# New order tables and PSUM banks for the five engines of a gated attention and expert block

### Which function is being tuned?

```python
x   = x + tanh(g0) * attention(layernorm(x), ctx)     # x: (4, 1024, 256), ctx: (4, 154, 256), 16 heads of 16
x   = x + tanh(g1) * ffn(layernorm(x))                # 8 experts of 256 x 256, top 1

attention: q, k, v = x @ w_q.T, ctx @ w_k.T, ctx @ w_v.T
           softmax(q k^T / 4) v, then @ w_o.T
ffn:       logits = x @ router_w.T + router_b; expert = argmax; weight = max(softmax(logits))
           out = (x @ expert_w[expert].T + expert_b[expert]) * weight
```

### Which lines change?

All five order tables and the bank string are replaced; the code of the steps, their number and their sizes, the DMAs and the two groups stay as they are. The places of the steps that matter most (a number is a place in the engine's list):

```diff
 PE_STEPS = {
-    "w_turn": (2, 3, 4),
-    "x_turn": (5, 8, 22, 23, 102, 105, 107, 108, 134, 143, 167, 168, 204, 211, 276, 277),
-    "wo_turn": (7,),
-    "query": (15, 16, 47, 48, 112, 121, 125, 150, 178, 202, 273, 274, 283, 289, 329, 382),
-    "max_turn": (55, 96, 161, 207, 278, 334, 386, 443),
-    "project": (172, 177, 229, 268, 304, 320, 352, 362, 417, 446, 453, 459, 483, 485, 495, 496),
-    "rank": (406, 506),
-    "inv": (440, 447, 511, 514),
+    "w_turn": (0, 1, 2),
+    "wo_turn": (4,),
+    "x_turn": (14, 15, 16, 18, 41, 42, 127, 136, 141, 144, 201, 202, 231, 232, 257, 262),
+    "query": (20, 28, 29, 36, 73, 91, 145, 147, 168, 218, 219, 234, 327, 339, 341, 392),
+    "max_turn": (58, 105, 146, 197, 270, 306, 380, 424),
+    "project": (185, 209, 265, 292, 305, 317, 366, 388, 423, 428, 455, 459, 481, 483, 494, 495),
+    "rank": (436, 507),
+    "inv": (447, 467, 512, 515),
...
 DVE_STEPS = {
-    "stats1": (1, 2, 14, 66, 75, 81, 110, 145),
-    "wop": (5,),
-    "recip": (71, 77, 104, 111, 146, 162, 179, 206, 222, 238, 257, 282, 291, 299, 307, 314),
-    "norm": (74, 98, 138, 144, 156, 194, 198, 220, 244, 261, 277, 292, 297, 305, 313, 319),
-    "stats2": (143, 178, 215, 250, 294, 301, 311, 324),
-    "apply2": (155, 185, 227, 255, 296, 303, 315, 325),
-    "inv_b": (295, 337),
-    "combine": (312, 316, 317, 318, 326, 327, 329, 333, 334, 336, 338, 339, 340, 341, 342, 343, 344, 345, 346, 347,
+    "wop": (2,),
+    "stats1": (3, 4, 19, 60, 77, 109, 141, 148),
+    "recip": (78, 103, 119, 145, 147, 178, 199, 218, 224, 255, 258, 289, 294, 300, 306, 313),
+    "norm": (104, 120, 140, 159, 181, 201, 211, 227, 239, 271, 286, 293, 298, 305, 310, 317),
+    "stats2": (144, 209, 214, 257, 288, 302, 312, 323),
+    "apply2": (146, 212, 216, 261, 290, 303, 315, 325),
+    "inv_b": (304, 337),
+    "combine": (314, 316, 318, 324, 326, 327, 329, 332, 334, 336, 338, 339, 340, 341, 342, 343, 344, 345, 346, 347,
...
 POOL_STEPS = {
-    "pow2": (24, 26, 32, 34, 36, 45, 46, 62),
-    "gather": (37, 38, 39, 40, 41, 42, 43, 44, 49, 50, 56, 57, 58, 59, 60, 66, 67, 68, 69, 73, 74, 75, 80, 83, 84,
-    "out_scatter": (47, 48, 51, 52, 53, 54, 55, 61, 63, 64, 65, 70, 71, 72, 76, 77, 78, 79, 81, 82, 88, 89, 90, 94,
+    "pow2": (23, 29, 30, 34, 36, 37, 46, 59),
+    "gather": (38, 39, 40, 41, 42, 43, 44, 45, 49, 50, 53, 54, 57, 58, 62, 63, 67, 68, 69, 73, 74, 75, 78, 83, 84,
+    "out_scatter": (47, 48, 51, 52, 55, 56, 60, 61, 64, 65, 66, 70, 71, 72, 76, 77, 79, 80, 81, 82, 88, 89, 90, 94,
...
 SP_STEPS = {
     "bias_load": (0,),
-    "ctx_load": (1, 10, 15, 20),
-    "small_load": (2,),
-    "x_load": (3, 4, 13, 18, 31, 34, 41, 51),
-    "weight_load": (5, 6, 7, 8),
-    "kstack_load": (17, 21, 42, 69),
-    "qstack_load": (19, 23, 38, 46, 59, 73, 86, 101),
-    "max_load": (22, 27, 47, 55, 72, 88, 99, 113),
-    "den_load": (24, 25, 29, 32, 35, 39, 44, 45, 53, 54, 60, 61, 64, 67, 75, 77, 81, 83, 87, 90, 95, 96, 103, 105,
+    "ctx_load": (1, 12, 14, 19),
+    "weight_load": (2, 3, 4, 5),
+    "small_load": (6,),
+    "x_load": (7, 8, 17, 18, 22, 34, 35, 51),
+    "kstack_load": (13, 20, 47, 76),
+    "qstack_load": (21, 24, 30, 46, 58, 73, 89, 101),
+    "max_load": (23, 28, 36, 49, 65, 75, 94, 106),
+    "den_load": (25, 26, 32, 33, 39, 41, 45, 48, 52, 53, 60, 61, 68, 69, 74, 77, 78, 82, 90, 92, 93, 97, 104, 105,
...
-    "rec_load": (30, 37, 50, 52, 58, 66, 74, 82, 89, 94, 102, 110, 115, 120, 129, 134),
+    "rec_load": (31, 40, 44, 57, 59, 67, 72, 84, 88, 100, 102, 111, 115, 123, 128, 134),
...
 BANKS = (
-    "0123456701234576024137560245136702541370254637024163720146372014637201647302617403621740362157362145"
+    "0123456710235476102354761230457613204756132047356210473562104735612047356142073563516432507150674306"
...
```

More of the change, by code:

```diff
@@ L50 @@
-    "logits": (241, 290, 353, 400, 460, 476, 494, 504),
-    "rank": (406, 506),
-    "inv": (440, 447, 511, 514),
-    "s_turn": (468, 469, 488, 489, 497, 498, 503, 507, 508, 512, 515, 516, 519, 520, 523, 524, 527, 528, 531, 532,
+    "w_turn": (0, 1, 2),
+    "rw_turn": (3,),
+    "wo_turn": (4,),
+    "ctx_turn": (5, 12, 19, 215),
+    "keys": (6, 17, 100, 226),
+    "values": (7, 13, 213, 322),
+    "ew_turn": (8, 9, 10, 11, 21, 22, 26, 27),
+    "x_turn": (14, 15, 16, 18, 41, 42, 127, 136, 141, 144, 201, 202, 231, 232, 257, 262),
@@ new lines @@
+    "query": (20, 28, 29, 36, 73, 91, 145, 147, 168, 218, 219, 234, 327, 339, 341, 392),
+    "rough": (23, 24, 25, 30, 31, 32, 33, 34, 35, 37, 38, 39, 40, 43, 44, 45, 46, 47, 48, 49, 50, 51, 52, 53, 54, 55,
[8 rows of a table added]
+    "max_turn": (58, 105, 146, 197, 270, 306, 380, 424),
+    "score": (68, 69, 71, 78, 79, 80, 81, 82, 88, 89, 90, 93, 94, 95, 106, 107, 108, 109, 110, 111, 117, 118, 119,
[7 rows of a table added]
+    "weigh": (83, 96, 112, 120, 151, 159, 177, 192, 204, 205, 239, 249, 272, 282, 301, 310, 311, 326, 346, 356, 374,
+        384, 411, 413, 432, 442, 450, 451, 463, 470, 478, 482),
@@ L54 @@
+    "project": (185, 209, 265, 292, 305, 317, 366, 388, 423, 428, 455, 459, 481, 483, 494, 495),
+    "x2_turn": (220, 221, 312, 313, 328, 329, 399, 401, 440, 441, 473, 474, 490, 491, 501, 502),
+    "logits": (227, 318, 335, 406, 443, 479, 493, 504),
+    "rank": (436, 507),
+    "inv": (447, 467, 512, 515),
+    "s_turn": (484, 485, 488, 489, 497, 498, 503, 506, 509, 511, 514, 517, 519, 520, 523, 524, 527, 529, 530, 533,
         535, 536, 539, 540),
-    "expert": (486, 487, 490, 493, 499, 500, 505, 509, 510, 513, 517, 518, 521, 522, 525, 526, 529, 530, 533, 534,
+    "expert": (486, 487, 492, 496, 499, 500, 505, 508, 510, 513, 516, 518, 521, 522, 525, 526, 528, 531, 532, 534,
@@ L58 @@
 ACT_STEPS = {
[L59 to L71, removed]
[6 rows of a table removed]
-    "pv_copy": (41, 45, 54, 60, 68, 79, 91, 94, 115, 116, 128, 135, 145, 150, 169, 170, 182, 190, 198, 199, 214, 215,
-        232, 238, 243, 248, 257, 258, 270, 282, 287, 290),
-    "x2_copy": (136, 137, 165, 166, 200, 201, 226, 227, 262, 263, 278, 279, 293, 294, 298, 299),
-    "route_exp": (144, 168, 205, 231, 271, 286, 295, 301),
-    "s_copy": (275, 276, 291, 292, 296, 297, 300, 302, 303, 304, 305, 306, 307, 308, 309, 310, 311, 312, 313, 314,
+    "bias_part": (0, 11, 12),
+    "w_copy": (1, 2),
+    "tanh": (3,),
+    "rw_copy": (4,),
+    "ctx_copy": (5, 10, 19, 120),
+    "k1": (6, 17, 51, 129),
+    "v_copy": (7, 13, 119, 181),
+    "ew_copy": (8, 9, 21, 23),
+    "xt_copy": (14, 15, 16, 18, 28, 29, 69, 73, 75, 76, 106, 107, 131, 132, 144, 148),
+    "q1": (20, 24, 25, 27, 36, 46, 77, 80, 90, 124, 125, 133, 187, 197, 200, 226),
+    "q2": (22, 26, 31, 32, 52, 53, 79, 81, 115, 128, 146, 147, 190, 199, 218, 228),
+    "max_copy": (30, 54, 78, 103, 151, 167, 214, 237),
+    "exp": (33, 34, 35, 37, 38, 39, 40, 41, 43, 44, 45, 47, 48, 49, 55, 56, 57, 58, 59, 60, 62, 63, 64, 66, 67, 68,
[6 rows of a table added]
+    "pv_copy": (42, 50, 61, 65, 82, 86, 94, 101, 110, 111, 134, 140, 152, 156, 163, 171, 172, 186, 201, 205, 212,
+        222, 232, 233, 244, 253, 260, 261, 271, 277, 285, 288),
+    "x2_copy": (126, 127, 173, 174, 188, 189, 229, 230, 251, 252, 280, 281, 293, 294, 298, 299),
+    "route_exp": (142, 182, 196, 231, 259, 287, 295, 301),
+    "s_copy": (289, 290, 291, 292, 296, 297, 300, 302, 303, 304, 305, 306, 307, 308, 309, 310, 311, 312, 313, 314,
         315, 316, 317, 318),
@@ L115 @@
-    "combine": (312, 316, 317, 318, 326, 327, 329, 333, 334, 336, 338, 339, 340, 341, 342, 343, 344, 345, 346, 347,
+    "w_copy_d": (1,),
+    "wop": (2,),
+    "stats1": (3, 4, 19, 60, 77, 109, 141, 148),
+    "wo_copy": (5,),
+    "key_block0": (6, 70, 133, 205),
+    "k_rest": (7, 12, 79, 153),
+    "ew_copy_d": (8, 9, 14, 18),
+    "apply1": (10, 11, 28, 66, 84, 127, 142, 165),
+    "rq": (13, 20, 22, 29, 61, 71, 102, 106, 122, 149, 150, 161, 219, 226, 230, 259),
+    "maxima": (15, 16, 17, 21, 23, 24, 25, 26, 27, 30, 31, 32, 33, 34, 35, 36, 37, 38, 39, 40, 41, 42, 43, 44, 45,
[8 rows of a table added]
@@ L116 @@
+    "place": (291, 331),
+    "inv_a": (292, 296, 333, 335),
+    "inv_b": (304, 337),
+    "combine": (314, 316, 318, 324, 326, 327, 329, 332, 334, 336, 338, 339, 340, 341, 342, 343, 344, 345, 346, 347,
         348, 349, 350, 351),
```

62 lines of the change are left out of this document (21 added, 41 removed), and 58 rows, old and new, of tables (ACT_STEPS, DVE_STEPS, PE_STEPS).

### Where does the old version spend its time?

One profiled execution on the slowest core, in us unless ns is written; L12 is line 12 of the kernel. 1 busy time (PEld: TensorE's weight loads), 2 busy tenths in 40 slices (PEclk: granted clock), 3 DMA queues, 4 the chain that ended last, 5 costly groups with the idle time before them and its releaser, 6 DMA issues.

```text
span 473.6 us, 6463 instructions
## 1 busy us (share of the span) xinstructions
PE 351.9 (74%) x1766; PEld 198.2 (42%) x1766; DVE 271.5 (57%) x739; ACT 171.0 (36%) x372; POOL 159.6 (34%) x177
## 2 busy tenths in 40 slices
PE   1889598994669939967966995999983847656580
PEld 0746233333424513524343441364672735435460
DVE  2799795965849627916964894763571572121120
ACT  2352377652246524425514732657210101001010
POOL 7750130302005000201300100070265557777772
PEclk9998889997979988997986987999996997797886
DMA  5589892299941876793196497245738251334320
GB/s 157 169 249 152 112 106 85 80 117 147 115 70 39 92 68 152 128 157 92 37 119 108 115 114 170 57 121 143 214 122 190 75 179 67 89 96 139 109 88 21
DMA packets 48413, 55.13 MB, mean 116 GB/s; under 512 B 10740, under 2 KB 38134, under 8 KB 48380
## 3 DMA queue, kind: packets, MB, share of 16 engines
q1 hardware_dynamic: 42492, 42.11, 50.3%
q0 software_dynamic: 5888, 12.62, 9.1%
HBM read 28.46 MB, written 14.70 MB: 91 GB/s over the span
## 4 chain that ended last, share of the span: by engine, by line
DMA 31%; PE 28%; issue 13%; DVE 10%; POOL 7%; SPq 6%; ACT 2%; POOLq 1%; ACTq 0%; DVEq 0%
DMA out<-xs,ids 8%; DMA qstack<-qp 6%; DMA rec_row<-rec_rows 5%; DMA den_pack<-pv 5%; PE bank L660 5%; SPq L474 4%; DMA qstack<-nmT 4%; POOL xs L1238 4%; PE bank L678 4%; PE bank L676 3%; PE bank L637 3%; PE bank L627 3%; PE bank L762 3%; PE bank L690 3%; DVE mx L976 2%
## 5 line engine op out<-in xcount | busy, mean ns | idle before, releaser
L976 DVE TENSOR_REDUCE mx<-bank 128x3 f32<-128x462 f32 (+1 forms) x192 | 99.4, 574 | 20.5 <-PE bank L637 20.2
L804 ACT ACTIVATE probs<-bank 128x512 f32<-128x512 f32 x160 | 85.6, 604 | 40.5 <-PE bank L660 33.7
L637 PE MATMUL bank<-kblock,qp 128*128 128x462 bf16 (+1 forms) x192 | 54.9, 368 | 13.1 <-DVE mx L976 7.5
L660 PE MATMUL bank<-qstack,kstack 97*128 97x512 bf16 x128 | 46.0, 419 | 24.5 <-DMA qstack<-nmT 8.0
L762 PE MATMUL bank<-ewT,xsT 128*128 x184 | 57.4, 449 | 2.7 <-ACT xsT L904 2.6
L1144 DVE SCALAR_TENSOR_TENSOR xs<-bank,xs 128x256 f32<-128x256 f32 x46 | 20.1, 480 | 64.0 <-PE bank L764 63.8
L1238 POOL DMA_INDIRECT xs<-token_rows,ids x46 | 47.9, 1042 | 22.3 <-DMA out<-xs,ids 11.6
L1219 POOL TENSOR_TENSOR qp<-rq,qp 128x512 bf16<-128x512 f32 x16 | 18.4, 1163 | 107.8 <-ACT qp L870 107.8
L1247 POOL DMA_INDIRECT out<-xs,ids x46 | 46.4, 1009 | 18.2 <-issue 9.3
L904 ACT COPY xsT<-bank 128x512 f32<-128x512 f32 (+1 forms) x24 | 13.4, 572 | 92.6 <-PE bank L749 92.6
L749 PE MATMUL bank<-ident,xs 128*128 128x128 f32 x92 | 16.3, 311 | 39.0 <-DMA xs<-token_rows,ids 23.6
(11 more groups left out here) (146 smaller groups left out, 458.3 us busy)
## 6 DMA issues: line engine op xcount, KB each, us to landing
qstack<-qp SPq DMA_DIRECT2D x48, 256.0 KB, 9.8
token_rows<-shared_b SPq DMA_DIRECT2D x8, 1026.0 KB, 7.6
xn<-in_x SPq DMA_DIRECT2D x8, 512.0 KB, 5.9
shared_b<-in_x SPq DMA_DIRECT2D x8, 512.0 KB, 3.5
rec_row<-rec_rows SPq DMA_DIRECT2D x16, 256.0 KB
xs<-in_L_ffn_expert_w SPq DMA_DIRECT2D x2, 1024.0 KB, 8.0
pv<-pv SPq DMA_DIRECT2D x64, 32.0 KB, 2.3
kstack<-kp SPq DMA_DIRECT2D x24, 80.0 KB, 5.0
```

The costliest lines, as they stand in the source:

```text
L637: pe.matmul(F[:, 0:(hi - lo) * KV], qp[0][:, c, t * P:(t + 1) * P], kblock[:, c, lo:hi, :], start=True, stop=True).then_inc(made["rough"], 1)
L660: mm = pe.matmul(F[:, :], kstack[:, b % 2, slot(h0 + k), 0:P], qstack[:, slot(h0 + k), part(hf)], start=True, stop=True)
L804: act.activation(probs[:, g % 2, k, :], F[:, :], ACT.Exp, scale=SCALE).then_inc(probs_done, 1)
L976: dve.tensor_reduce(mx[:, t, :].rearrange("p (h c) -> p h c", c=C)[:, lo:hi, c], F[:, 0:(hi - lo) * KV].rearrange("p (h k) -> p h k", k=KV ...
```

### How long did it take before?

| | us |
|---|---|
| median of 3 runs (lowest, highest) | 475.07 (471.98, 476.18) |
| the profiled execution's own time | 475.66 |
| its span, first to last instruction | 473.6 |
| PE busy in the span | 351.9 (74%) |
| DVE busy | 271.5 (57%) |
| ACT busy | 171.0 (36%) |
| POOL busy | 159.6 (34%) |
| mean granted clock of PE, as a share of full speed | 0.890 |

### What did the forecast say?

Bounds: DVE to the first `score`, then PE with 47.6 us of waits, POOL in the tail. First `expert` at 60.5 + 230.7 + 7.1 + 14 - 7 = 305.3 us for 336.7, tail +4: 448 us, range 434 to 470.

### What happened to the run time?

New time over old: 0.9597, so faster.

The changed kernel takes 456.49 us, the median of four runs (455.19 to 458.36), where the kernel before takes 475.62 in its four (471.98 to 476.78): a ratio of 0.9597, with a 95% interval of 0.9539 to 0.9656. 448 was forecast, in a range of 434 to 470. The profiled execution took 455.19 us with a span of 453.2, against 475.66 and 473.6 before.

The account below looks back on a forecast made before the run.

Parts of the forecast that it names:

- PE's work: First `score` to first `expert`: counted work 273.9 x 0.842, or 230.7 us busy, less 7 us of clock.
- The mechanism: Six long PE waits, 40.5 us, come from small transfers behind qstack loads; longer distances to their followers shrink them.
- The start: Up to the first `score`, DVE the bound: 60.5 us for 56.8, between 0 and 8 later.
- The waits: PE's waits, first `score` to first `expert`: 14 us behind qstack loads plus 7.1 kept, for 47.6 before.
- the distance from what lets SP issue the load: Counted work to a follower's first user, halves 2 to 7: 15.4 to 21.5 us, need 20.8, shortfalls 15.9.
- No PE wait over 5 us: Profile sign between first `score` and first `expert`; longest PE wait behind half 7's load, at `norm` 10.
- `q2` at no cost: ACT's `q2` of the next half, waiting for the whole load, gets 16 to 27 us from half 1 on.
- The clock: PE's seven half-clock stretches, 109.6 to 297.3 us: 7 us less, between 0 and 15; fewer than seven remain.
- The tail: POOL's new scatter and gather order from the first `expert` on: +4 us, between -3 and +12.
- Slower, by loads that stretch: Rival 3: loads of halves 2 to 7 at 25.9 us each, no clock gain, 482 us; chance 0.09.
- Nothing moves: Rival 4: waits go to other steps one for one, front near 337, about 475 us; chance 0.06.
- the second rival: Followers of qstack loads stay late in part, need 23.5 us, only 3 us of clock: 466 us; chance 0.14.

Follow-up runs that it names:

- a_near: The changed kernel with six `recip` and `norm` steps of DVE's list alone put 4 to 7 places earlier: 491.15 us, ratio 1.0259 to the kernel before.
- b_far: The kernel before with five `recip` and `norm` steps put 5 to 7 places later in DVE's list alone: 477.58 us, ratio 1.0021.
- b_small: The kernel before with the qstack loads of halves 2 to 7 cut to an eighth of their width, output not the reference's: 421.52 us, ratio 0.8826.
- b_rows: The kernel before with each load's DMA filling every sixth row of qstack, kstack likewise, instead of 16 neighbouring rows: 423.16 us, ratio 0.8891.
- a_tail: The changed kernel with POOL's list from `gather` 0 on in the order of the kernel before: 464.85 us, ratio 0.9749 to the kernel before.
- b_q2far: The kernel before with five DVE steps later and a second room for query parts 2 and 3, so `q2` waits for an earlier load: 474.23 us, ratio 0.9995.

### Why was the prediction right, and where its steps missed?

The profiled execution was forecast at 448.3 us and took 455.19. The 6.9 us are four misses: start -1.3, PE's work +5.9, waits +6.9, tail -4.6.

**The mechanism held.** The six long waits were named as small transfers caught behind loads of qstack, and the gain as longer distances. Loads of an eighth show the first. a_near shows that the distances are needed. In two points the account of the waits was off. "All six long waits" were tied to `recip`, `norm` and one `max_load`, but the one behind the load of half 6 is `score` 100 waiting for `max_load` 5, not `recip` 9, as b_far shows. And the `rec_load`s are of 256 KB, not small. The total came out right in part because the tail's miss paid for part of the front's.

**The start: right.** 60.5 us was forecast, 59.2 measured.

**The waits: 21.1 forecast, 28.0 measured.** The failed part is the step "the distance from what lets SP issue the load". It took the load to be let go by `q3`. It also waits until the scores of two halves back have read the room it fills. In the kernel after `q3` of half 5 ended at 164.5 us, but its load was issued at 180.07, after `score` 79 (ended at 179.5) and behind `rec_load` 6 in SP's list:

```profile
162.19 2.27 POOL L1219 TENSOR_TENSOR qp<-rq,qp 128x512 bf16<-128x512 f32 x2 [17.22 <-ACT qp L870]
```

```profile
180.07 4.64 SPq L474 DMA_DIRECT2D qstack<-qp  x6
```

There is a third thing that lets a load go, its place in SP's list, and the step left that out too. The load of half 6 was issued at 218.76, though `q3` had ended at 213.8 and the last of the scores it needs at 209.4: it stood behind `rec_load` 8, issued at 218.02.

With the later of the first two as the start, the distances of after are 15.6, 16.1, 14.1, 12.5, 18.7 and 15.1 us for halves 2 to 7, where 15.4 to 21.5 were given. The needs worked out from the kernel before fall as well (half 4 to 17.8, half 6 to 18.7, half 7 to 14.3; the mean from 20.8 to 18.4). The shortfalls become 18.6 us; the waits at those places measured 5.65, 3.36, 1.98, 0, 3.67 and 6.63, together 21.3. So the sum improves from 15.9, but not half by half: half 5 had the shortest distance (12.5) and no wait. One need for all halves is too coarse; what makes them differ was not measured. To this come followers that the step did not look for, issued ahead of the load, such as `rec_load` 8 with 5.99 us.

**The long waits.** "No PE wait over 5 us" missed by one, of 5.41. It is behind `norm` 8 and half 6; the longest of DVE's is, as forecast, behind half 7 at `norm` 10 (6.63).

**`q2` at no cost: wrong in its reason.** It was to have 16 to 27 us of distance and so no waits; ACT still waits 10.2 us in `q2` for loads, from 26.9. What these cost in the kernel after was not measured by itself.

**The clock: 7 us forecast, some 4 at most.** PE's half-clock stretches in the front of after, to be read against the earlier trace rows: start and end, PE busy, the granted clock in the third column from the right, and their sum:

```profile
59.60:63.00 3.40, 3.40 (x7) 0.50 0.44 82
104.00:107.40 3.40, 3.40 (x11) 0.50 0.12 28
...
226.90:233.70 6.80, 5.95 (x15) 0.50 1.16 115
...
274.60:281.50 6.90, 4.00 (x17) 0.51 0.16 31
sum 30.80, PE 27.02; mean PE 3.86
```

Six stretches lie behind 100 us, for seven before, with 23.6 us of work for 30.4. So "fewer than seven" came true by one, and little was won: the stretch at 104 stands behind a PE wait of 2.62 us, that at 274.6 behind one of 2.27, and a wait of 3.08 lies in it. The one at 144.9 has only 0.9 us of PE waits in the 11 us ahead of it, so the waits do not account for every stretch. The price is read from b_small: 30.4 us less of half-clock work came with 13.3 us less busy time, or 0.44 us for each. Over the whole front half-clock work fell from 35.5 to 27.0 us, which at that price is 3.7 us, and the front's busy time fell by 2.7. The step took the clock to rise with the long waits gone, and counted on half of it; the waits were broken up rather than removed, and most stretches stayed. The rule cited with it, from the Trainium skill, "TensorE: Matmul & The Clock Gate" (Part 1, The HAM clock gate), that activity releases the throttle, fits b_rows, where PE waits 9.9 us in the front and one stretch, from 206 to 213 us, is left. The kernel after does not test it, as its waits are not gone; the stretch at 144.9, with PE at work ahead of it, speaks against taking all stretches for the price of waits.

**The tail: wrong sign.** +4 us was forecast, -0.5 measured, and a_tail shows that the new list of POOL is some 6 us better than the old one under these tables, not worse. The step counted the rooms that gathers wait for, and these waits are indeed longer with the new list (15.9 us for 10.4). It left out the other side: a scatter waits for its `combine` (5.5 us for 19.5), and a run of five scatters holds up every gather behind it.

**The rivals.** Slower, by loads that stretch: the DMA share did rise, from 0.67 to 0.73, but the largest of the six waits was 6.63 us. Nothing moves: not so for the whole change, but it is what DVE's part of it does alone (b_far) and with `q2` freed as well (b_q2far). The time lies between the forecast and the second rival (466).

**What stays open.** Which parts of the new tables beside DVE's carry the gain: PE's, ACT's and SP's orders were not tried apart, as the waits of one table rest on the places in another. And why the new order is 7 to 12 us slower where loads are cheap was not followed up.

### What carries over to other kernels?

When the longest waits of several engines all stand behind one kind of transfer, ask first why that transfer is slow, and only then how to order the work around it: here a new order won 19 us, and other rows for the same bytes won 53 with the old order. A distance between a trigger and its follower must start from the last thing that lets the trigger go; a load waits for its data, for its room and for what stands ahead of it in its queue. And a wait mended at one place is won only if nothing stands close behind it: two edits that removed 15 us of DVE's waits and 26 us of ACT's left the time where it was.

### What was not expected of the hardware?

- A DMA of 256 KB issued 0.7 us before a load of 1.5 MB was used 8.3 and 7.4 us after its issue (`rec_load` 8 and 6 of the kernel after), and one with no such load near after 3.9 us (`rec_load` 7). Transfers just ahead of a load suffer as well as those behind it.
- A DMA of 256 KB onto 16 neighbouring partitions lands in 9.8 us at the median among its five fellows, and onto 16 partitions six apart in 5.3. A 16 KB one behind it falls from 6.8 to 2.5 with the tables of after, and stays at 2.2 with those of before.
- In the kernel after, stretches at 1.2 GHz stand behind PE waits of no more than 2 to 3 us, at 104 us (2.62) and 274.6 us (2.27), and the one at 144.9 us behind 11 us with 0.9 us of waits.
